# Softplus differences on GpSimd and silu guards as Relu(x + 32) on ScalarE in a selective-scan kernel

### What is the reference?

```python
def mamba_block(x, ip_w, cw, cb, xp_w, dtp_w, dtp_b, A_log, Dp, op_w):
    xz = jnp.einsum('bsd,ed->bse', x, ip_w)
    xi, z = jnp.split(xz, 2, axis=-1)
    conv = jax.lax.conv_general_dilated(xt, cw[:, None, :], (1,), [(DC_ - 1, 0)], feature_group_count=DI_) + cb[:, None]
    xi = jax.nn.silu(conv.transpose(0, 2, 1))
    xdbl = jnp.einsum('bse,fe->bsf', xi, xp_w)
    dt, Bm, Cm = jnp.split(xdbl, [DR_, DR_ + DS_], axis=-1)
    dt = jax.nn.softplus(jnp.einsum('bsr,er->bse', dt, dtp_w) + dtp_b)
    A = -jnp.exp(A_log)
    dA = jnp.exp(dt[..., None] * A)
    dBu = dt[..., None] * Bm[:, :, None, :] * xi[..., None]
    # scan over t: h = dA[t] * h + dBu[t];  ys[t] = sum over s of h * Cm[t]
    y = ys.transpose(1, 0, 2) + xi * Dp
    y = y * jax.nn.silu(z)
    return jnp.einsum('bse,de->bsd', y, op_w)
```

### Which lines change?

The guard of each silu, min(e, 1e19) + 1 on GpSimd between two ScalarE activations, goes away: ScalarE first takes Relu(x + 32), then Exp(32 - that), and the added 1 becomes the bias of Ln. In the softplus, c - 1 becomes a ScalarE activation behind Ln, its difference with ln goes from VectorE to GpSimd, and so does the last difference, dt = r - c. The Square for the clamp moves one piece later on ScalarE.

```diff
@@ -27,6 +27,7 @@
 STATES, DT_RANK, CONV = 16, 8, 4
 LAYERS = 4
 EPS = 1e-5
+REACH = 32.0
 BANK = 512
 ARENA = 19203 + 1280
 QUADS = HEADS // 4
@@ -137,8 +138,8 @@
         for k, n in enumerate(("ln01", "ln02", "ln03", "ln31", "ln32", "ln33")):
             ph[n] = dict(k=4 * k, ready=(ln["done"], 4 * k + 4), **ln)
         mb = phase("mamba", "pre_full pre_e pre_l pre_s pre_t pre_done raw w_z w_x w_o fold built rate diag nega0 nega "
-                            "sq ms lnv rs hn conv cv xe xc xl xs xi z_full z ze zc zl zg zs xd_full x96 bfull bev cfull cev "
-                            "wbc zdt_full abs relu er e w l q s1 s2 dt u dtfull ufull da dbu h hc yfull yg o_full resid")
+                            "sq ms lnv rs hn conv cv xr xe xl xs xi z_full z zr ze zl zg zs xd_full x96 bfull bev cfull cev "
+                            "wbc zdt_full abs relu er e w l v q s1 s2 dt u dtfull ufull da dbu h hc yfull yg o_full resid")
         fin = phase("fin", "sq ms lnv rs xn")
 
 
@@ -1042,10 +1043,12 @@
                     nc.scalar.activation(B["cv"][:, 0, i, :], ps_front, ACT.Identity, bias=layer_vector(l, V_CONVB + i)).then_inc(s["cv"], 1)
                 if n == 4:
                     act.wait_ge(s["cv"], g * 2 + 2)
-                    nc.scalar.activation(ex, whole(B["cv"]), ACT.Exp, scale=-1.0).then_inc(s["xe"], 1)
+                    nc.scalar.activation(ex, whole(B["cv"]), ACT.Relu, bias=REACH).then_inc(s["xr"], 1)
+                    act.wait_ge(s["xr"], g + 1)
+                    nc.scalar.activation(ex, ex, ACT.Exp, scale=-1.0, bias=REACH).then_inc(s["xe"], 1)
                 if n == 5:
-                    act.wait_ge(s["xc"], g + 1)
-                    nc.scalar.activation(ex, ex, ACT.Ln).then_inc(s["xl"], 1)
+                    act.wait_ge(s["xe"], g + 1)
+                    nc.scalar.activation(ex, ex, ACT.Ln, bias=1.0).then_inc(s["xl"], 1)
                     act.wait_ge(s["xl"], g + 1)
                     nc.scalar.activation(ex, ex, ACT.Exp, scale=-1.0).then_inc(s["xs"], 1)
                 if n in (6, 7):
@@ -1055,7 +1058,10 @@
                 if n == 7:
                     act.wait_ge(s["z"], g * 2 + 2)
                     act.wait_ge(s["zs"], g + 1)
-                    nc.scalar.activation(ez, whole(B["zs"], p), ACT.Exp, scale=-1.0).then_inc(s["ze"], 1)
+                    nc.scalar.activation(ez, whole(B["zs"], p), ACT.Relu, bias=REACH).then_inc(s["zr"], 1)
+                if n == 8:
+                    act.wait_ge(s["zr"], g + 1)
+                    nc.scalar.activation(ez, ez, ACT.Exp, scale=-1.0, bias=REACH).then_inc(s["ze"], 1)
                 if n == 8:
                     act.wait_ge(s["xd_full"], g + 1)
                     act_copy(B["x96"][0:96, :], ps_front[0:96, :]).then_inc(s["x96"], 1)
@@ -1072,15 +1078,16 @@
                     act_copy(B["bsb"][:, p, :], ps_front).then_inc(s["bev"], 1)
                     act.wait_ge(s["e"], g + 1)
                     nc.scalar.activation(whole(B["c"]), ex, ACT.Identity, bias=1.0).then_inc(s["w"], 1)
-                    nc.scalar.activation(whole(B["cv"]), ex, ACT.Square, scale=0.5 ** 0.5).then_inc(s["q"], 1)
                     act.wait_ge(s["w"], g + 1)
                     nc.scalar.activation(a, whole(B["c"]), ACT.Ln).then_inc(s["l"], 1)
+                    nc.scalar.activation(whole(B["c"]), whole(B["c"]), ACT.Identity, bias=-1.0).then_inc(s["v"], 1)
                 if n == 12:
                     act.wait_ge(s["cfull"], g + 1)
                     act_copy(B["csb"][:, p, :], ps_front).then_inc(s["cev"], 1)
+                    nc.scalar.activation(whole(B["cv"]), ex, ACT.Square, scale=0.5 ** 0.5).then_inc(s["q"], 1)
                 if n == 13:
-                    act.wait_ge(s["zc"], g + 1)
-                    nc.scalar.activation(ez, ez, ACT.Ln).then_inc(s["zl"], 1)
+                    act.wait_ge(s["ze"], g + 1)
+                    nc.scalar.activation(ez, ez, ACT.Ln, bias=1.0).then_inc(s["zl"], 1)
                 if n == 14:
                     act.wait_ge(s["zl"], g + 1)
                     nc.scalar.activation(ez, ez, ACT.Exp, scale=-1.0).then_inc(s["zg"], 1)
@@ -1119,21 +1126,14 @@
                 dve.sem_inc(c, n)
 
             def front(n, g, l, p, slot):
-                a, c, cv = (whole(B[x]) for x in ("a", "c", "cv"))
+                c, cv = whole(B["c"]), whole(B["cv"])
                 if n == 1:
                     dve.wait_ge(s["rs"], g + 1)
                     nc.vector.scalar_tensor_tensor(B["hn"][:, CONV - 1:], slot_of(slot), layer_vector(l, V_NORM), ps_front, ALU.mult, ALU.mult).then_inc(s["hn"], 1)
-                if n == 11:
-                    dve.wait_ge(s["l"], g + 1)
-                    nc.vector.scalar_tensor_tensor(c, c, -1.0, a, ALU.add, ALU.subtract).then_inc(s["s1"], 1)
                 if n == 12:
                     dve.wait_ge(s["q"], g + 1)
                     dve.wait_ge(s["s1"], g + 1)
                     nc.vector.scalar_tensor_tensor(c, c, 0.0, cv, ALU.max, ALU.min).then_inc(s["s2"], 1)
-                if n == 13:
-                    dve.wait_ge(s["er"], g + 1)
-                    dve.wait_ge(s["s2"], g + 1)
-                    nc.vector.tensor_tensor(whole(B["dt"], p), whole(B["r"]), c, ALU.subtract).then_inc(s["dt"], 1)
 
             def gate(i, g, p):
 
@@ -1203,13 +1203,6 @@
                         nc.gpsimd.tensor_copy(w_bc[:, k, i], w_x[:, at:at + STATES].unsqueeze(1).to_broadcast([P, 8, STATES])).then_inc(s["wbc"], 1)
 
             def front(n, g, l, p, slot):
-                ex, ez = whole(B["ex"]), whole(B["ez"])
-                if n == 4:
-                    pool.wait_ge(s["xe"], g + 1)
-                    nc.gpsimd.tensor_scalar(ex, ex, 1e19, 1.0, ALU.min, ALU.add).then_inc(s["xc"], 1)
-                if n == 8:
-                    pool.wait_ge(s["ze"], g + 1)
-                    nc.gpsimd.tensor_scalar(ez, ez, 1e19, 1.0, ALU.min, ALU.add).then_inc(s["zc"], 1)
                 if n == 6:
                     pool.wait_ge(s["xs"], g + 1)
                     nc.gpsimd.tensor_tensor(whole(B["xi"], p), whole(B["cv"]), whole(B["ex"]), ALU.mult).then_inc(s["xi"], 1)
@@ -1217,7 +1210,14 @@
                     pool.wait_ge(s["relu"], g * 2 + 2)
                     pool.wait_ge(s["e"], g + 1)
                     nc.gpsimd.tensor_tensor(whole(B["r"]), whole(B["r"]), whole(B["ex"]), ALU.add).then_inc(s["er"], 1)
+                if n == 11:
+                    pool.wait_ge(s["l"], g + 1)
+                    pool.wait_ge(s["v"], g + 1)
+                    nc.gpsimd.tensor_tensor(whole(B["c"]), whole(B["c"]), whole(B["a"]), ALU.subtract).then_inc(s["s1"], 1)
                 if n == 13:
+                    pool.wait_ge(s["er"], g + 1)
+                    pool.wait_ge(s["s2"], g + 1)
+                    nc.gpsimd.tensor_tensor(whole(B["dt"], p), whole(B["r"]), whole(B["c"]), ALU.subtract).then_inc(s["dt"], 1)
                     pool.wait_ge(s["xi"], g + 1)
                     pool.wait_ge(s["dt"], g + 1)
                     nc.gpsimd.tensor_tensor(whole(B["u"], p), whole(B["dt"], p), whole(B["xi"], p), ALU.mult).then_inc(s["u"], 1)
```

### Where does the old version spend its time?

How to read it: one execution, slowest core, us unless ns; L and a number is a source line. 1 busy time by engine, 2 the same in 40 slices (tenths; PEclk the granted TensorE clock), 3 DMA queues, 4 the chain that set the end, 5 groups by cost and what they waited for, 6 DMA issues and landing times.

```text
span 2822.2 us, 38034 instructions
## 1 busy us (share of the span) xinstructions
PE 2314.9 (82%) x13484; PEld 1228.7 (44%) x13484; DVE 2021.1 (72%) x2267; ACT 1333.0 (47%) x2874; POOL 1539.5 (55%) x996
## 2 busy tenths in 40 slices
PE   8888888898677777877877777788787788888888
PEld 5665554555333333333333333333332366555456
DVE  4455447557299998999989999899999644545573
ACT  4445443433354554545454545455554354545334
POOL 3233323113387888878787878877887333334130
PEclk9999999999799998999899999989998799999999
DMA  3000010010000000000000000000000000000000
GB/s 109 0 0 0 0 69 0 0 70 0 10 1 1 1 3 4 12 1 1 1 6 12 1 1 1 6 3 1 1 1 1 0 1 0 0 0 1 1 0 15
DMA packets 9357, 23.54 MB, mean 8 GB/s; under 512 B 1360, under 2 KB 5808, under 8 KB 8208
## 3 DMA queue, kind: packets, MB, share of 16 engines
q1 hardware_dynamic: 9232, 21.87, 2.1%
HBM read 20.82 MB, written 1.05 MB: 8 GB/s over the span
## 4 chain that ended last, share of the span: by engine, by line
DVE 30%; issue 28%; PE 24%; POOL 12%; ACT 6%; POOLq 0%; DVEq 0%; DMA 0%; SPq 0%; ACTq 0%
DVE ps L1161 11%; DVE arena L1166 10%; POOL arena L530 7%; PE ps L610 3%; PE ps L949 3%; PE ps L584 3%; POOL arena L1209 3%; DVE arena L1136 2%; PE ps L901 2%; POOL arena L1234 2%; PE ps L593 2%; PE ps L572 1%; ACT arena L1092 1%; PE ps L601 1%; PE ps L735 1%
## 5 line engine op out<-in xcount | busy, mean ns | idle before, releaser
L1234 POOL TENSOR_TENSOR arena<-arena 128x640 f32<-128x640 f32 x512 | 800.1, 1572 | 262.6 <-DVE arena L1166 262.4
L1166 DVE TENSOR_TENSOR_SCAN arena<-arena,ps 128x640 f32<-128x640 f32 x512 | 761.2, 1487 | 17.7
L949 PE MATMUL ps<-arena,rep 32*128 32x320 f32 x2048 | 450.8, 515 | 285.1 <-DVE arena L1166 168.2
L1092 ACT ACTIVATE arena<-ps 128x638 f32<-128x638 f32 x512 | 357.4, 698 | 456.0 <-PE ps L941 454.3
L240 ACT ACTIVATE arena<-ps 128x512 f32<-128x512 f32 (+3 forms) x488 | 267.9, 561 | 529.6 <-PE ps L593 152.9
L530 POOL TENSOR_TENSOR arena<-arena 128x1024 f32<-128x1024 f32 x128 | 242.2, 1893 | 479.8 <-DVE arena L478 479.8
L1161 DVE TENSOR_TENSOR ps<-ps,arena 128x640 f32<-128x640 f32 x512 | 417.7, 816 | 85.9 <-PE ps L949 85.6
L941 PE MATMUL ps<-arena,rate 32*128 32x320 f32 x2048 | 451.5, 519 | 2.2 <-DVE arena L1136 2.2
L949 PEld LDWEIGHTS ps<-arena,rep 32*128 32x128 f32 x2048 | 172.3, 197 | 554.3 <-DVE arena L1166 329.8
L243 DVE COPY arena<-ps 128x512 f32<-128x512 f32 (+1 forms) x344 | 242.5, 710 | 213.6 <-PE ps L291 85.0
L416 ACT ACTIVATE arena<-ps,arena 128x256 f32<-128x256 f32 x512 | 235.1, 477 | 73.8 <-DVE arena L472 73.8
(11 more groups left out here) (144 smaller groups left out, 3465.0 us busy)
## 6 DMA issues: line engine op xcount, KB each, us to landing
bq<-in_bq SPq DMA_DIRECT2D x5, 1024.0 KB, 5.8
bo<-in_bo SPq DMA_DIRECT2D x3, 1024.0 KB, 7.8
m<-in_mtaps SPq DMA_DIRECT2D x4, 512.0 KB, 4.5
resid<-in_x SPq DMA_DIRECT2D x4, 256.0 KB, 4.1
wk<-in_wk SPq DMA_DIRECT2D x2, 512.0 KB, 4.6
wv<-in_wv SPq DMA_DIRECT2D x2, 512.0 KB, 7.5
wo<-in_wo SPq DMA_DIRECT2D x2, 512.0 KB, 8.5
wf<-in_wf SPq DMA_DIRECT2D x2, 512.0 KB, 9.0
```

Source lines behind the costliest of these rows:

```text
L949: mm = nc.tensor.matmul(ps_u(n, k), rep[rows, q * 8:q * 8 + 8, :].rearrange("p e n -> p (e n)"), B["u"][rows, p, i, :], start=True, stop=True)
L1092: nc.scalar.activation(B["da"][:, n % DEEP, :, 1:SEQ], ps_dt_pair[:, :, 1:SEQ], ACT.Exp).then_inc(s["da"], 1)
L1166: nc.vector.tensor_tensor_scan(whole(B["h"], n % HDEEP), whole(B["da"], n % DEEP), ps_dbu(n), 0.0, ALU.mult, ALU.add).then_inc(s["h"], 1)
L1234: nc.gpsimd.tensor_tensor(B["h"][:, n % HDEEP], B["h"][:, n % HDEEP], B["csb"][:, p:p + 1, :].to_broadcast([P, 2, SEQ]), ALU.mult).then_in ...
```

### How fast was the old version?

| | |
|---|---|
| time, median of 3 (lowest to highest) | 2819.78 us (2819.78 to 2822.59) |
| profiled execution, its own time and span | 2823.96 us, 2822.2 us |
| busy over the span: TensorE, VectorE, ScalarE, GpSimd | 82%, 72%, 47%, 55% |
| stretch 763 to 2222 us (the 32 turns), 1459.00 us: busy VectorE | 1322.58 us |
| the same stretch: GpSimd, TensorE, ScalarE | 1164.20, 1143.35, 723.81 us |
| page, L1161, 512 times: busy, idle before it | 417.7 us, 85.9 us |
| page, L1166, 512 times: busy, idle before it | 761.2 us, 17.7 us |

### What was expected?

The prediction took VectorE to bound the 32 turns. Its terms, 0 + 1.9 + 0.9 = 2.8 us a turn less 0.2 for collisions, gave 2.6 x 32 = 83 us gained: 2737 us, range 2705 to 2778.

### Faster or slower?

The kernel now needs 2.7% more time.

The kernel with the change takes 2893.42 us (median of 4, 2889.84 to 2894.86) against 2819.78 us: 1.0266 times the time before, 95% interval 1.0239 to 1.0293. It is slower by 74 us, 2.3 us in each of the 32 turns, where 83 us of gain were forecast.

The account below looks back on a forecast made before the run.

Parts of the forecast that it names:

- VectorE is what the end waits for, so count what leaves its sequence: In the 32 turns VectorE is busy 1322.58 of 1459.00 us; gain counted as what leaves its own sequence per turn.
- way to end slower, slow differences on GpSimd: GpSimd's two differences take over 3 us each, clamp and dt come late, about 2835 us; chance of slower 0.05.
- Taking the first difference away from VectorE gains near 0.: L1128: what it frees goes into a new wait of about 2.3 us ahead of the clamp; or loses 0.6.
- all new collisions: Across each turn: 0.2 us taken off the summed gain of 2.8 us.
- The last difference leaves VectorE for good, 1.9 us.: L1136: 1.9 of its 2.00 us gained a turn; GpSimd delivers dt early enough for the last burst.
- The first guard gains 0.9 us.: First silu: decay about 1.2 us sooner partly ends L1161's 1.50 us wait; extra Relu opens about 0.5; gain about 0.9.

### Why the forecast of 83 us gained became 74 us lost

**The main cause of the measured loss is TensorE's clock, which falls in gaps that the change opens.** VectorE now reaches the gate (its multiply of y by silu(z)) 1.4 us later, while the matmuls ahead of it come sooner; on ScalarE the extra Relu puts one step's decay (the exponential) later. TensorE stands idle for 4.1 us in most turns waiting for the first and 2.1 us (1.3 before) for the second, and the granted clock falls to 0.50. Over 1200 us of the turns the mean clock went from 0.92 to 0.86. The skip and reduce matmuls ahead of the next spread then take up to 1.4 and 1.3 us (0.81 and 0.74 at the full clock), and VectorE waits 160.5 us in all for spreads where it was 85.6. With added matmuls that fill TensorE's gaps and leave the other engines' instructions as they are, the changed kernel took 2796.20 us in place of 2893.42, at a clock of 0.99: 97 us, more than the whole loss. The same filling left the kernel before at 2819.00 us. At a held clock the change is thus a gain of 0.8%.

The clock is not a cause by itself, though: the late clamp on VectorE (the limiting step of the softplus, which now waits for GpSimd) makes one of the two gaps so long. Exchanging two GpSimd operations, so that the difference which the clamp waits for comes ahead of the sum max(x, 0) + e, brings the clamp 1.5 us sooner and also took away the loss without any filling (2812.06 us, 81 us less). Both together gave 2746.85 us, 147 us less and not 97 + 81, so the two overlap.

*The frame: "VectorE is what the end waits for, so count what leaves its sequence".* This is the step that failed. It took the durations of the other engines as given. VectorE's idle time ahead of its multiply in PSUM was wait for TensorE, and TensorE's rate went with how it was kept fed: less work on VectorE with later hand-overs left TensorE's waiting as long in sum (310 and 312 us in the turns), but moved 125 us of it to one place ahead of matmuls that VectorE then waits for. Of the 156 us between the forecast and the measured time, 97 went with the clock; the other 59 lie in the terms below. The trace of before had the warning: granted clock 0.92 in the turns, and rows of the same matmul at 0.54 and 0.90 us. The forecast's way to end slower, slow differences on GpSimd, wasn't it either: they took 1.54 us each.

*"Taking the first difference away from VectorE gains near 0."* The wait was right: 2.3 us forecast, 2.49 measured. Its consequence was mis-sized. The clamp behind it, at 0.80 us before, took 2.07, as GpSimd had begun its next multiply 0.15 us earlier, and VectorE's next multiply started 1.4 us later in its turn than before (6.7 us behind the end of the scan ahead of the first difference, in place of 5.3). The term is -1.4 us a turn, and the clamp's 1.27 us more are most of it; the forecast had 0.2 us for all new collisions. The Trainium skill (SBUF — State Buffer, section "SBUF: two separate sides") says that of a VectorE operation with two inputs in SBUF and a GpSimd operation that reads SBUF the one that starts first blocks the other for its whole instruction. The trace agrees: with the order on GpSimd exchanged the clamp started 0.15 us behind the sum and took 2.07 us, and then held up the following multiply to 2.12 us, which takes 1.54 alone.

*"The last difference leaves VectorE for good, 1.9 us."* Right: VectorE's next multiply now starts 0.4 us after the gate's start in place of 2.3, and within the turns no spread waits for dt (the first one of all waited 3.9 us, once).

*"The first guard gains 0.9 us."* Mis-sized. With the clock held VectorE's waits in the steps concerned fall from 0.56 + 1.50 us before to 0.21 + 0.55 + 0.55 + 0.20, a gain of 0.55. With the clock free the guards gain nothing: moved alone they took 2825 us, from 2815 to 2844 with the clock. In the changed kernel the gap ahead of that decay's spread grew from 1.3 to 2.1 us, the skip matmul behind it took 0.98 to 1.42 us in 22 of 25 turns (0.81 before), and the wait of 1.50 us that was to shrink grew to 2.14 in the turn read.

The terms at a held clock, -1.4 + 1.9 + 0.55 = 1.05 us a turn, stand against (2819.00 - 2796.20) / 32 = 0.71 measured between the two filled kernels; some of the rest may be the added matmuls' own, which wasn't separated. That the clamp's lateness is most of what is missing at a held clock was tried: with that difference ahead of the sum on GpSimd the clamp waits 0.99 us instead of 2.49, and the filled kernel took 2746.85 us, 49 us less and within 10 us of the forecast of 2737. That it comes so near is no success of the forecast: it is another kernel, with another order on GpSimd and with added matmuls. Without the filling the same exchange was worth 81 us; the shorter wait gave 49 at a held clock, and the clock rose with the exchange from 0.86 to 0.89.

What stays open: why the guards alone fall into two groups of times. Both have the same instructions; that the clock goes with the time is seen, what decides between them isn't. Nor is it shown why the clock falls behind one gap and not behind another of the same length.

### What carries over to other kernels?

Before moving work off the busiest engine, look at the granted clock of TensorE in that stage and at the gaps where TensorE waits; a change that hands over later by about 1 us, as here, may cost more in the half rate behind the gap than it frees. To tell the clock from the wait, fill the gaps with matmuls that nobody reads, in the kernel before as well as after: a gain in one of them while its clock rises, and none in the other, points to half-rate matmuls that somebody waits for. An operation moved to GpSimd costs its place in GpSimd's order, and the VectorE operation that it releases can run into GpSimd's next one (here 0.15 us after that had begun, which made 0.80 us into 2.07); put what VectorE waits for first. Read more than one turn before taking its gaps for the usual ones.

### What did the runs show of the hardware?

- TensorE's granted clock fell to 0.50 in or behind gaps of 2.1 to 4.1 us, but not behind each: with the softplus part alone the skip behind a gap of 4.2 us took 0.78 to 0.84 us in 8 of 18 turns, and with the two GpSimd operations exchanged, behind one of 2.5 to 2.6, 0.78 in 13 of 22; in the others it took 1.4. In three of 25 turns of the changed kernel it had fallen already at the output projection (2.39 us for four matmuls at 1521.88), with gaps of 0.49 and 0.93 us close ahead; with the same two gaps ahead the projection took 1.34 us in the other 22. The Trainium skill (TensorE: Matmul & The Clock Gate, section "What's actually happening") says that the clock is throttled by default and that activity releases the throttle, with 1.2 and 2.4 GHz as the two states. The granted clock here has these two levels, 0.50 and 1.00.
- The half rate cost time only where somebody waited: raising the clock of the kernel before from 0.92 to 0.99 left its time unchanged, and raising that of the changed one from 0.86 to 0.99 gave 97 us.
- On GpSimd, in the kernel before, a tensor-scalar of two operations (min, add) over 128x640 float32 took 2.35 us, a tensor-tensor of the same size 1.54 us: one input was not cheaper than two.
- A VectorE operation with two inputs in SBUF, 0.80 us alone, took 2.07 us when a GpSimd operation of 1.54 us had begun 0.15 us earlier.
